# Low-rank groups of four samples with high and low parts stacked on partitions, in a conditioned FFN kernel

**Profiler page.** One profiled execution on the slowest core, in us unless ns is written; L12 is line 12 of the kernel. 1 busy time (PEld: TensorE's weight loads), 2 busy tenths in 40 slices (PEclk: granted clock), 3 DMA queues, 4 the chain that ended last, 5 costly groups with the idle time before them and its releaser, 6 DMA issues.

```text
span 1346.0 us, 22137 instructions
## 1 busy us (share of the span) xinstructions
PE 1310.5 (97%) x6897; PEld 1117.0 (83%) x6897; DVE 742.5 (55%) x1426; ACT 563.5 (42%) x1048; POOL 233.0 (17%) x256
## 2 busy tenths in 40 slices
PE   6999999999989999999999999999999999999898
PEld 5788888888878888888878888888888888888776
DVE  4556445664456444665456445664456544553775
ACT  3454434553354434553355434543354434442211
POOL 4022111221121211231121311231121111210000
PEclk9999999999999999999999999999999999999999
DMA  4564344533454344533454344533454334530785
GB/s 147 169 196 130 92 119 134 164 96 105 120 151 137 90 123 132 152 114 99 120 156 136 97 124 129 154 107 101 119 165 122 91 108 118 156 120 12 254 260 204
DMA packets 131117, 179.14 MB, mean 133 GB/s; under 512 B 50541, under 2 KB 67566, under 8 KB 128814
## 3 DMA queue, kind: packets, MB, share of 16 engines
q1 hardware_dynamic: 120238, 149.81, 37.1%
q0 software_dynamic: 10752, 27.80, 7.1%
HBM read 152.38 MB, written 25.17 MB: 132 GB/s over the span
## 4 chain that ended last, share of the span: by engine, by line
PE 83%; DVE 5%; DMA 4%; issue 3%; SPq 2%; ACT 2%; POOL 0%; DVEq 0%; ACTq 0%; POOLq 0%
PE bank L1150 26%; PE bank L1151 26%; PE bank L1152 26%; DMA res<-x_cols 1%; DVE da_lo L862 1%; DMA ag_raw<-d_scratch 1%; PE bank L1167 1%; PE bank L1231 1%; ACT da_hi L701 1%; PE bank L1168 1%; DMA out_cols<-w_raw 1%; SPq L448 1%; SPq L447 1%; DVE s L1121 1%; DVE x_lo L862 1%
## 5 line engine op out<-in xcount | busy, mean ns | idle before, releaser
L633 POOL DMA_INDIRECT b_raw<-b_gu,lora_now x176 | 171.6, 975 | 945.3 <-DVE bup_lo L862 883.7
L1150 PE MATMUL bank<-x_hi,wgate_hi 128*128 128x512 f32 x352 | 140.1, 398 | 6.1 <-issue 6.1
L1150 PE MATMUL bank<-act_hi,wdown_hi 128*128 128x512 f32 x352 | 141.6, 402 | 0.0
L1150 PE MATMUL bank<-x_hi,wup_hi 128*128 128x512 f32 x352 | 138.6, 394 | 0.0
L1151 PE MATMUL bank<-x_lo,wgate_hi 128*128 128x512 f32 x352 | 137.8, 392 | 0.0
L1151 PE MATMUL bank<-x_lo,wup_hi 128*128 128x512 f32 x352 | 137.8, 392 | 0.0
L1151 PE MATMUL bank<-act_lo,wdown_hi 128*128 128x512 f32 x352 | 137.6, 391 | 0.0
L1152 PE MATMUL bank<-x_hi,wgate_lo 128*128 128x512 f32 x352 | 137.6, 391 | 0.0
L1152 PE MATMUL bank<-act_hi,wdown_lo 128*128 128x512 f32 x352 | 137.3, 390 | 0.0
L1152 PE MATMUL bank<-x_hi,wup_lo 128*128 128x512 f32 x352 | 137.1, 389 | 0.0
L862 DVE TENSOR_TENSOR wgate_lo<-w_raw,wgate_hi 128x512 fp32r<-128x512 f32 x88 | 60.9, 692 | 128.9 <-ACT wgate_hi L701 128.9
(11 more groups left out here) (236 smaller groups left out, 3178.3 us busy)
## 6 DMA issues: line engine op xcount, KB each, us to landing
w_raw<-w SPq DMA_DIRECT2D x264, 256.0 KB, 2.8
x_raw<-x_rows SPq DMA_DIRECT2D x32, 256.0 KB, 2.7
ag_raw<-a_gu SPq DMA_DIRECT2D x128, 64.0 KB
d_scratch<-d_raw SPq DMA_DIRECT2D x8, 1024.0 KB, 5.7
res<-x_cols SPq DMA_DIRECT2D x30, 256.0 KB, 3.3
x_scratch<-res SPq DMA_DIRECT2D x30, 256.0 KB, 2.1
ad_raw<-a_dn SPq DMA_DIRECT2D x128, 48.0 KB, 1.8
w_raw<-x_scratch SPq DMA_DIRECT2D x24, 256.0 KB, 3.5
```

Of the source, the lines that this page charges most:

```text
L633: nc.gpsimd.indirect_dma_start(b_raw[:, a, w, :], None, b_gu, bass.IndirectOffsetOnAxis(lora_now[:, rows.par, w:w + 1], 0), element_offset ...
L1150: nc.tensor.matmul(out, w[0], x[0], start=first, stop=False, skip_group_check=True)
```

**Old kernel.**

| what | before |
|---|---|
| median of 3 runs | 1341.78 us (1340.94 to 1343.08) |
| span of the profiled execution | 1346.0 us |
| PE busy | 1310.5 us (97%), 6897 matmuls |
| PEld (weight loads, overlapping) | 1117.0 us (83%), 6897 |
| DVE / ACT / POOL busy | 742.5 (55%) / 563.5 (42%) / 233.0 us (17%) |
| B row gathers (POOL) | x176, 171.6 us, 975 ns each |
| chain that ended last | PE 83%, DVE 5%, DMA 4%, issue 3% |

**Reference program.**

```python
def lora_add(base, inp, A, B):          # A, B of the sample's adapter
    t = einsum('bri,bni->bnr', A[lora_indices], inp)
    return base + einsum('bor,bnr->bno', B[lora_indices], t) * 0.5
gate = lora_add(x @ W_gate.T, x, A_gate, B_gate)
up   = lora_add(x @ W_up.T,   x, A_up,   B_up)
act  = silu(gate) * up
down = lora_add(act @ W_down.T, act, A_down, B_down)
# then: softmax over 64 clusters of down, thresholds, and a dense 512x512 layer masked by the hits
```

**Modification.** Windows of gate and up have 4 samples (128 columns) in place of 8. Each adapter's B rows are gathered twice, onto partitions 0-63 and again onto 64-127. The rank tile of gate holds its high part on the lower half and its low part on the upper half, that of up the other way round, so one matmul with the stacked tile gives B by (high + low). The A matrices of gate and up of 4 samples lie side by side, so one result of 128 rows holds both ranks. The down part and `final` keep windows of 8 samples.

```diff
-WIN = P // RANK * SEQ
+SPW = 4
+WIN = SPW * SEQ          # 128; NW = N // WIN = 4
+HR = SPW * RANK          # 64
+OCTET = P // RANK
+WIDE = OCTET * SEQ       # 256
+ND = N // WIDE           # 2
...
-    + [("base", m) for m in range(KD)] + [("lora", u) for u in range(2)]
+    + [("base", m) for m in range(KD)] + [("lora", 0)]
...
-        if c == FC - 1 and n:
-            yield "lora", 1, n
...
-        ranks = sb("ranks", [P, 2, N])
+        ranks = sb("ranks", [P, N])
+        hw = ranks
-        gu_hi, gu_lo = zip(*[pair(f"rank{q}", [P, N]) for q in ("gate", "up")])
+        gu = [sb(f"rank{q}", [P, N], F32R) for q in ("gate", "up")]
+        own = (slice(0, HR), slice(HR, P))
...
 # ScalarE, rank step
+                        for q in range(2):
+                            wait(act, pe[("gate", "up")[q]], t.count(FC, 0))
+                            copy(gu[q][own[q], :], ranks[own[q], :]).then_inc(hi["lora"], 1)
 # VectorE, rank step
+                        masked_half(front_bank(t, step, j), GATE)
+                        masked_half(front_bank(t, step, j), UP)
+                        for q in range(2):
+                            minus(gu[q][own[1 - q], :], ranks[own[q], :], gu[q][own[q], :]).then_inc(lo["lora"], 1)
...
 # TensorE, end of gate_up (NW is 2 before, 4 after)
                 for v in range(NW):
                     at = slice(v * WIN, (v + 1) * WIN)
-                    mm = product(bank_[:, at], (b_hi[q][:, v, :], b_lo[q][:, v, :]),
-                                 cols((gu_hi[q], gu_lo[q]), v * WIN, (v + 1) * WIN), first=False)
+                    nc.tensor.matmul(bank_[:, at], b_hi[q][:, v, :], gu[q][:, at], start=False, stop=False, ...)
+                    mm = nc.tensor.matmul(bank_[:, at], b_lo[q][:, v, :], gu[q][:, at], start=False, stop=True, ...)
 # TensorE, rank step: once a tile, not once each for gate and up
-                            at = (v * 2 * KD + 2 * k + j) * P
+                            at = (v * 2 * KD + 2 * k) * HR
                             mm = product(to[:, v * WIN:(v + 1) * WIN], cols(da, at, at + P), ...)
```

More of the change, by code:

```diff
@@ L29 @@
 ADAPTERS = 16
-WIN = P // RANK * SEQ
+SPT = N // SEQ
+SPW = 4
+WIN = SPW * SEQ
 NW = N // WIN
-SPW = P // RANK
-SPT = N // SEQ
+HR = SPW * RANK
+OCTET = P // RANK
+WIDE = OCTET * SEQ
+ND = N // WIDE
 CL = 64
@@ L187, in front_steps @@
         ("probs", 0), ("prep_a", 0), ("early_base", 2), ("expand", 0), ("early_base", 3), ("h", 0), ("base", 0),
-        ("base", 1), ("base", 2), ("base", 3), ("first_w", GATE), ("lora", 0), ("first_w", UP),
-        ("lora", 1)))
+        ("base", 1), ("base", 2), ("base", 3), ("first_w", GATE), ("first_w", UP),
+        ("lora", 0)))
 def adaln_ffn_kernel(nc, x_rows, x_cols, subj_rows, lora_rows, lora_index, cond_w, base_w, base_b, router_w,
@@ L220, in adaln_ffn_kernel @@
         da_hi, da_lo = pair("da", [P, KD * N])
-        bd_hi, bd_lo = pair("bd", [P, NW, D])
+        bd_hi, bd_lo = pair("bd", [P, ND, D])
         x_raw = sb("x_raw", [P, 2, D])
@@ L232, in adaln_ffn_kernel @@
         act_hi, act_lo = pair("act", [P, N])
-        hw = sb("hw", [P, N])
         hw_hi, hw_lo = pair("hw", [P, N])
         probs_t = hw_hi[0:2 * QUAD, :]
-        ranks = sb("ranks", [P, 2, N])
-        logit_t = ranks[0:2 * NR, 1, :]
-        xc = ranks[:, 0, :].rearrange("p (h k n) -> p h k n", h=2, k=KH)
-        cl_t = ranks[:, 0, :]
-        gu_hi, gu_lo = zip(*[pair(f"rank{q}", [P, N]) for q in ("gate", "up")])
+        ranks = sb("ranks", [P, N])
+        logit_t = ranks[0:2 * NR, :]
+        xc = ranks[:].rearrange("p (h k n) -> p h k n", h=2, k=KH)
+        cl_t = ranks[:]
+        hw = ranks
+        gu = [sb(f"rank{q}", [P, N], F32R) for q in ("gate", "up")]
+        own = (slice(0, HR), slice(HR, P))
         d_raw = sb("d_raw", [P, KD, N])
-        bd_raw = d_raw[:, 0:NW, :]
+        bd_raw = d_raw[:, 0:ND, :]
         base_hi, base_lo = pair("base", [P, KD, D])
@@ L256, in adaln_ffn_kernel @@
         rbias = sb("rbias", [P, NR])
-        rank_mask = sb("rank_mask", [P, SPW, SEQ])
+        rank_mask = sb("rank_mask", [P, OCTET, SEQ])
         mix_mask = sb("mix_mask", [P, SPB, SEQ])
@@ L278, in adaln_ffn_kernel @@
         lora_now = sb("lora_now", [P, 2, NW], U32)
+        octet_row = sb("octet_row", [P, TILES * ND], U32)
+        octet_now = sb("octet_now", [P, 2, ND], U32)
         index_i = sb("index_i", [1, BATCH], I32)
@@ L344, in adaln_ffn_kernel @@
         y_buf = [w_raw[:, a, q, :] for a in range(2) for q in range(3)] + [ad_flat[:, 0:N], ad_flat[:, N:2 * N]]
-        hit_spread = gu_hi[0][:].rearrange("p (b c) -> p b c", b=BLK)
-        ident_r = gu_hi[1][:, 0:P]
+        hit_spread = gu[0][:].rearrange("p (b c) -> p b c", b=BLK)
+        ident_r = gu[1][:, 0:P]
+        hit_mask = (act_hi, act_lo)
         def dense_bank(q, m):
@@ L509, in _ @@
             sp.dma_start(subj_i[:], subj_rows).then_inc(in_index, 16)
-            sp.dma_start(lora_i[:], lora_rows).then_inc(in_index, 16)
+            for at in (0, HR):
+                sp.dma_start(lora_i[at:at + HR, :], lora_rows).then_inc(in_index, 16)
             load_x(t0, 0)
@@ L612, in set_lora_rows @@
                     .then_inc(pool_lora, 1)
-                pool.wait_ge(pool_lora, t.count(1, 1))
+                nc.gpsimd.tensor_copy(octet_now[:, t.par, :], octet_row[:, bass.ds(t.count(ND, 0), ND)])\
+                    .then_inc(pool_lora, 1)
+                pool.wait_ge(pool_lora, t.count(2, 2))
             def gather_mix(t):
@@ L645, in serve @@
                         passed(pool)
-                        for w in range(NW):
+                        for w in range(ND):
                             nc.gpsimd.indirect_dma_start(
                                 bd_raw[:, w, :], None, b_dn,
-                                bass.IndirectOffsetOnAxis(lora_now[:, t.par, w:w + 1], 0)).then_inc(in_bd, 16)
+                                bass.IndirectOffsetOnAxis(octet_now[:, t.par, w:w + 1], 0)).then_inc(in_bd, 16)
                     if step == "gate" and j == 7 and t.next().exists():
@@ L671, in _ @@
                                     base=0, channel_multiplier=1).then_inc(pool_const, 1)
-            nc.gpsimd.affine_select(rank_mask[:], rank_mask[:], [[-RANK, SPW], [0, SEQ]], ALU.is_ge, 0.0,
+            nc.gpsimd.affine_select(rank_mask[:], rank_mask[:], [[-RANK, OCTET], [0, SEQ]], ALU.is_ge, 0.0,
                                     base=0, channel_multiplier=1).then_inc(pool_const, 1)
@@ L678, in _ @@
                                     base=SEQ - 1, channel_multiplier=-1).then_inc(pool_const, 1)
-            nc.gpsimd.affine_select(rank_mask[:], rank_mask[:], [[RANK, SPW], [0, SEQ]], ALU.is_ge, 0.0,
+            nc.gpsimd.affine_select(rank_mask[:], rank_mask[:], [[RANK, OCTET], [0, SEQ]], ALU.is_ge, 0.0,
                                     base=RANK - 1, channel_multiplier=-1).then_inc(pool_const, 1)
-            pool.wait_ge(index_made, 2)
+            pool.wait_ge(index_made, 4)
             gather_mix(t0)
@@ L733, in serve @@
                     elif step == "prep_b":
-                        act.wait_ge(in_bd, 16 * NW * t.count(1, 1))
+                        act.wait_ge(in_bd, 16 * ND * t.count(1, 1))
                         act.wait_ge(pe["gate"], t.count(FC, 3))
@@ L779, in serve @@
                         act.wait_ge(spare_free, t.count(SPARE, USE[step, j] + 1))
-                        wait(act, pe[("gate", "up")[j]], t.count(FC, 0))
-                        copy(gu_hi[j][:], ranks[:, j, :]).then_inc(hi["lora"], 1)
+                        for q in range(2):
+                            wait(act, pe[("gate", "up")[q]], t.count(FC, 0))
+                            copy(gu[q][own[q], :], ranks[own[q], :]).then_inc(hi["lora"], 1)
                     elif step in ("gate", "up"):
@@ L797, in serve @@
                             act.wait_ge(rank_made, t.count(1, 1))
-                            copy(x_hi[:], ranks[:, 0, :]).then_inc(hi["rank"], 1)
+                            copy(x_hi[:], ranks[:]).then_inc(hi["rank"], 1)
                         if t.has_chunk(j + 1):
@@ L843, in copy_hits @@
                 act.wait_ge(pe["hits"], q.count(1, 1))
-                copy(ranks[:, q.par, :], spare[:]).then_inc(hits_copied, 1)
+                copy(hit_mask[q.par][:], spare[:]).then_inc(hits_copied, 1)
             prepare(Tile(0, 1))
@@ L888, in masked, with masked_half @@
                 return nc.vector.tensor_tensor(
-                    out.rearrange("p (w n) -> p w n", w=NW), psum[:].rearrange("p (w n) -> p w n", w=NW),
-                    rank_mask[:].rearrange("p s c -> p (s c)").unsqueeze(1).to_broadcast([P, NW, WIN]), ALU.mult)
+                    out.rearrange("p (w n) -> p w n", w=ND), psum[:].rearrange("p (w n) -> p w n", w=ND),
+                    rank_mask[:].rearrange("p s c -> p (s c)").unsqueeze(1).to_broadcast([P, ND, WIDE]), ALU.mult)
+            def masked_half(psum, q):
+                rows = own[q]
```

(46 more changed lines are left out.)

**Outcome.** The edit cost 2.9% of the run time.

| | before | after |
|---|---|---|
| median, same chip, 4 runs each | 1342.29 us | 1383.41 us (1381.77 to 1387.83) |
| ratio to before, 95% interval | | 1.0294 (1.0266 to 1.0322) |
| span of the profiled execution | 1346.0 us | 1383.2 us |
| mean granted TensorE clock in it | 0.997 | 0.986 |

The account below looks back on a forecast made before the run. TensorE, busy 97% of the span, was taken to bound the kernel: 1341.8 + 33 - 2 = about 1372 us, or 1362 with 0.107 us a load. It said 1369 us, 8 times in 10 between 1357 and 1382.

Parts of the forecast that it names:

- 0.112 us from load to load, +0.19 us in each of 176 stages, +33 us: Gate and up chunk ends: eight 128-column products at 0.112 us take 0.90 us for 0.71, +33 us over 176 stages.
- -2 us for the rank products: Gate and up rank products become one, 48 of 128 columns for 48 of 256: 0.3 us a tile, -2 us.
- The doubled gathers, roundings and residuals stay hidden; I add nothing: Beside TensorE: VectorE +48 us, ScalarE +40 us, GpSimd's gathers about 343 us, all hidden in 10.3 us chunks, so nothing added.
- The 0.06 us after a 128-column product is not a rate: After a narrow B product the next starts 0.06 us later, but its own successor comes later, so no rate shows.
- The fast end: Rival: loads hidden, 0.06 us a product, 0.23 us less a stage, 2.8 less a tile, about 1279 us; faster 0.04.
- A quarter rate: Smaller rival on the slower side: narrow products take 0.21 us each, about 1550 us; no chance of its own given.

**Why the kernel became slower, and where the prediction was right.**

The prediction was 1369 us, with a range of 1357 to 1382, from a before of 1341.78 us. Measured were 1383.41 us beside a before of 1342.29 us; the ratio of 1.0294 applied to 1341.78 gives 1381 us. So the result lies at the upper end of the range, 1.4 us outside it or 1 us inside it by these two readings. Direction and main mechanism were right, the size was 12 to 14 us too low.

The main cause of the 41 us is that halving the columns of the B products, the low-rank products that end each of the 176 gate and up stages, hardly shortens them, while their number grows from 6 to 8 a stage. A product of 128 columns with 128 weight columns of its own comes every 0.111 us, one of 256 columns every 0.118 us, and a stage grew from 0.95 to 1.13 us. Three measurements show it. With 6 products of 256 columns put back alone, the kernel took 1354.1 us, 29 us less. With all 8 products widened to 256 columns it took 1383.9 us, as with 128; the clock stood a little higher there (mean 0.991 for 0.986), without which it would have been some 7 us more, where a pace set by the columns would have made it 75. With 8 products of 128 columns but only 64 weight columns it took 1329.2 us, and their spacing fell to 0.06 us. So a narrow product doesn't cover the next weight load, and the load is what one pays for; that it is the load, and not the rows written, which were halved with the weight columns, rests on the loads standing 0.11 us apart throughout a stage.

The Trainium skill, TensorE: Matmul & The Clock Gate, section LDWEIGHTS (loading the stationary operand), has the load take columns / 1.2 ns, whatever the rows. An estimate by that rule is 107 ns for 128 columns and 53 ns for 64; the measured spacings of 111 and 60 ns agree, with 4 to 7 ns on top, while the recorded duration of one load is longer (0.19 and 0.14 us).

Point by point:

- "0.112 us from load to load, +0.19 us in each of 176 stages, +33 us": right. The trace has 0.111 us and 0.18 us a stage, 32 us; PE's busy time grew by 32.4 us between the kernel with 6 wide B products and the change, the time by 29 us, as PE's waits shrank from 36.1 to 29.0 us.
- "-2 us for the rank products": right only where the clock stays up, and this is the step that failed. Forty-eight products of 0.111 us for 0.118 us save 0.3 us a tile. But they stand in a row for over 5 us, and in 3 of 8 tiles of the profiled execution the granted clock fell from 1.00 to 0.50 on the way, for 10 to 14 us each time, some 4.8 us lost in tile 1. The sum had no term for that. Widening the rank products to 256 columns took 12 us off (1371.5 us, mean clock 0.999 for 0.986); leaving them narrow but dealing them out between the full products of the down part took 14 us off (1369.5 us, clock 0.994), of which some 3 us are shorter waits of PE. With 12 us for the clock the sum of 1372 would have been 1384 us, and the 1369 that was said 1381.
- "The doubled gathers, roundings and residuals stay hidden; I add nothing": nearly right. With TensorE's products put back as they were and the rest left doubled, the kernel took 1349.5 us, 2 to 8 us above before. Which part of the change makes them is open. The added work was forecast well: VectorE 49 us more for the 48 said, ScalarE 38 for 40, the gathers 364 us for 343.
- "The 0.06 us after a 128-column product is not a rate": right. The first narrow product of a stage shows the same 0.05 us, though the weight load of its successor starts only with it and all loads stand 0.11 us apart; the rest shows at the end of the stage, where the first full product holds its turn for 0.29 us and not 0.23.
- The two rivals fell. The fast end (about 1279 us, loads wholly hidden) would have needed 0.06 us at 128 weight columns, which was seen only at 64. A quarter rate (0.21 us each) would have made every stage 0.8 us longer; spacings of 0.21 us were seen in the first 27 us of the span, as in the kernel before, and where the clock was at half.

The three parts, 29 us for the B products, 12 to 14 for the clock and 2 to 8 for the rest, make 43 to 51 us and not 41. They aren't independent: undoing the B part and the rank part together gives 34 us, not 41 to 43, because with wide B products PE idles more (37.0 us for 29.0 in the profiles), and the clock also fell at other places (mean 0.995). In busy time the sum closes: 32 us for the B products, 15 for the clock (0.014 of 1383.2 us lost for 0.003 of 1346.0) and -2 for the rank products are 45 us, and PE was busy 43.7 us longer; 6.5 us less idle time make that 37 us in the spans of the two profiles.

**What to carry to other kernels.**

Before cutting matmuls narrower, count them: if each brings weights of its own, 128 columns cost almost what 256 do, so a split pays only where the number of products falls or the weights get narrower too. Be wary of dozens of narrow products in a row, above all right behind a wait: dealt out between full ones, with no wait ahead, the same work kept the clock and the kernel was 14 us faster. Read the pace from the distance of the starts, and the granted clock in stretches of a few us around any new dense stage, not only its mean.

**What the runs showed of the hardware that was not expected.**

TensorE's clock fell though TensorE had hardly been idle. In tile 1 the rank stage began at 198.5 us behind a wait of 0.47 us, the longest around it, and after 3 us of 128-column products the clock went from 2.4 to 1.2 GHz; it came back at 211.6 us, 4.8 us after the 512-column products had begun. The kernel before has two falls. One is in its tile 0, at 50 to 54 us, where products wait several times; of the other the timeline shows no product for 2.79 us, and soon after the spacing of full products doubles.

```profile
391.06 0.50 PE L1150 MATMUL bank<-x_hi,wgate_hi 128*128 128x512 f32 x1 [2.79 <-issue]
...
392.32 0.63 PE L1151 MATMUL bank<-x_lo,wgate_hi 128*128 128x512 f32 x1
392.75 0.63 PE L1152 MATMUL bank<-x_hi,wgate_lo 128*128 128x512 f32 x1
```

The Trainium skill, TensorE: Matmul & The Clock Gate, section Part 1: The HAM clock gate, has the clock depend on how busy the engine has been recently, and names idle time as what lowers it. The fall behind 2.79 us agrees with that; the one in tile 1 shows that narrow products can do it with the engine idle for no longer than 0.47 us.

Which of the rank stages it hits differs: tiles 0, 1 and 3 of the change in its profile, the same with six B products of 256 columns, tiles 0 and 3 with eight of them, tiles 0, 1, 3 and 5 with half the weight columns. The traces of these four kernels hold 28 unbroken narrow rank stages in tiles 1 to 7. Sixteen begin behind a wait of PE of 0.3 to 1.2 us, and the clock fell in 8 of them; twelve begin behind a wait of at most 0.12 us, and it fell in none. With 256-column rank products 10 of 14 stages begin behind a wait of 0.3 to 0.8 us, and it fell in none. So in these traces it took both, narrow products in a row and a short wait just before them, and even then it came only half of the time. No run removed the wait alone, and what decides in the other half was not tried.
